# Experts' weights split tile by tile, router scores in column tiles, indirect stores without waits, new orders

**Profiler page.** One profiled execution on the slowest core, in us unless ns is written; L12 is line 12 of the kernel. 1 busy time (PEld: TensorE's weight loads), 2 busy tenths in 40 slices (PEclk: granted clock), 3 DMA queues, 4 the chain that ended last, 5 costly groups with the idle time before them and its releaser, 6 DMA issues. The chain is left out here.

```text
span 2667.6 us, 51259 instructions
## 1 busy us (share of the span) xinstructions
PE 2375.0 (89%) x17850; PEld 1645.5 (62%) x17850; DVE 1802.5 (68%) x5846; ACT 1355.4 (51%) x2419; POOL 903.3 (34%) x847
## 2 busy tenths in 40 slices
PE   4898999989999849999999994599999999999996
PEld 2465555556555528888988883345555555655554
DVE  4677787777776535454444443778888888888863
ACT  2465565655655413333333331156666666666664
POOL 1435554555543220000000003434445444444400
PEclk7899999999999969999999997699999999999998
DMA  5576666666665167778778763554445555444520
GB/s 151 177 215 207 212 212 210 212 204 208 206 183 151 48 224 260 286 278 284 255 278 288 245 236 123 166 153 141 136 128 147 153 162 160 135 136 128 151 81 17
DMA packets 259618, 490.09 MB, mean 184 GB/s; under 512 B 25608, under 2 KB 191240, under 8 KB 249416
## 3 DMA queue, kind: packets, MB, share of 16 engines
q1 hardware_dynamic: 241944, 435.10, 51.8%
q0 software_dynamic: 17456, 52.19, 5.6%
HBM read 299.51 MB, written 186.52 MB: 182 GB/s over the span
## 5 line engine op out<-in xcount | busy, mean ns | idle before, releaser
L951 ACT ACTIVATE a_pr<-a_bank 128x512 f32<-128x512 f32 (+1 forms) x1152 | 633.9, 573 | 437.1 <-PE a_bank L1395 408.0
L1251 DVE CUSTOM_DVE_ANT_0 a_junk<-a_bank,a_smask 128x256 bf16<-128x256 f32 (+3 forms) x1536 | 649.1, 463 | 179.3 <-PE a_bank L1495 123.6
L1864 PE MATMUL e_bank<-e_xh,e_under 128*128 128x512 f32 (+1 forms) x1248 | 362.0, 375 | 1.4 <-DVE e_xl L1840 1.4
L1539 PE MATMUL a_bank<-a_pr,a_va 128*32 128x256 f32 (+3 forms) x4096 | 333.4, 410 | 17.2 <-ACT a_pr L951 13.6
L1395 PE MATMUL a_bank<-a_mask,a_identb 128*128 128x512 bf16 (+2 forms) x1152 | 345.5, 300 | 0.0
L1495 PE MATMUL a_bank<-a_kst,a_qst 96*128 96x128 bf16 (+3 forms) x1024 | 257.3, 309 | 43.4 <-DVE a_nmax L1251 25.3
L1521 PE MATMUL a_bank<-a_qst,a_kst 98*128 98x512 bf16 (+3 forms) x1024 | 250.4, 302 | 5.1 <-ACT a_pr L951 3.5
L1864 PEld LDWEIGHTS e_bank<-e_xh,e_under 128*128 128x128 f32 x1248 | 222.5, 189 | 40.8 <-DVE e_xl L1840 1.8
L1751 POOL DMA_DIRECT2D results_dram<-e_yt x39 | 29.3, 751 | 611.5 <-DVE e_yt L1819 594.0
L1864 PE MATMUL e_bank<-e_xl,e_under 128*128 128x512 f32 (+1 forms) x624 | 233.5, 374 | 0.0
L1774 ACT ACTIVATE e_sa<-e_bank,e_b 128x512 f32<-128x512 f32 (+1 forms) x156 | 101.3, 650 | 248.3 <-PE e_bank L1864 225.0
(11 more groups left out here) (233 smaller groups left out, 5148.3 us busy)
## 6 DMA issues: line engine op xcount, KB each, us to landing
e_under<-ws_dram SPq DMA_DIRECT2D x39, 2048.0 KB, 8.8
a_parts_dram<-a_parts SPq DMA_DIRECT2D x224, 256.0 KB
e_under<-ws_dram SPq DMA_DIRECT2D x39, 1024.0 KB, 5.9
e_under<-a_parts_dram SPq DMA_DIRECT2D x96, 384.0 KB, 7.0
a_kst<-a_parts_dram SPq DMA_DIRECT2D x96, 384.0 KB, 7.3
a_parts_dram<-a_parts SPq DMA_DIRECT2D x32, 768.0 KB
ws_dram<-a_ws SPq DMA_DIRECT2D x24, 1024.0 KB
a_qst<-a_parts_dram SPq DMA_DIRECT2D x64, 384.0 KB, 4.1
```

What stands on the lines that cost most here:

```text
L951: nc.scalar.activation(pr[b][:, h:h + per, :], TB_[at % 2][:, 0:per * w].rearrange("p (h w) -> p h w", h=per), ACT.Exp, scale=scale).then_ ...
L1251: last = nc.vector.tensor_tensor_reduce(junk[:, at % 2, j * w:(j + 1) * w], SB_[at % 2][:, j * w:(j + 1) * w], smask[:, T - w:T], scale=-1 ...
L1539: last = nc.tensor.matmul(PVB[32 * j:32 * (j + 1), q0:q0 + w], va[i % 2][:, b, (g * HG + j) * VW:(g * HG + j) * VW + 32], pr[b][:, j, :], ...
L1864: last = nc.tensor.matmul(out[:, 0:s.columns], first(s.slot, low)[:, kc, col:col + P], x[s.slot][:, kc, 0:s.columns], start=(p == 0), stop ...
```

**Starting point.**

- time, median of 3 runs: 2661.7 us (2660.03 to 2670.12)
- the profiled execution: time, span: 2669.5 us, 2667.6 us
- busy time: PE, PEld, DVE, ACT, POOL: 2375.0, 1645.5, 1802.5, 1355.4, 903.3 us
- DMA moved, mean rate: 490.09 MB, 184 GB/s
- PE's longest wait at the change of the first stage to the second: 25.3 us, for the first tile's rows
- PE's waits for a maximum (`a_nmax` at line 1251), over the span: 71.8 us in 86
- PE busy in 960 to 1000 us and 1640 to 1680 us: 7.82 and 10.47 us of 40

**Reference program.**

```python
def _L0_ffn_ref(x, Wr, br, Wl1, bl1, Wl2, bl2, biases_N):
    D, H, N, K = (256, 512, 8, 2)
    scores_BSN = jnp.einsum('bsd,nd->bsn', x, Wr) + br
    w_BSN = jax.nn.softmax(scores_BSN, axis=-1)
    _, idx_BSK = jax.lax.top_k(scores_BSN + biases_N[None, None, :], K)
    val_BSK = jnp.take_along_axis(w_BSN, idx_BSK, axis=-1)
    val_BSK = val_BSK / jnp.sum(val_BSK, axis=-1, keepdims=True)
...
    h_NM2H = jnp.einsum('md,ndh->nmh', x_MD, Wl1) + bl1[:, None, :]
    a_NMH, b_NMH = (h_NM2H[..., :H], h_NM2H[..., H:])
    y_NMD = jnp.einsum('nmh,nhd->nmd', jax.nn.silu(a_NMH) * b_NMH, Wl2) + bl2[:, None, :]
...
x = L0_attn_x
x = x + _L0_attn_ref(_layernorm(x, axis=-1), L0_attn_Wqkv, L0_attn_Wout)
x = x + _L0_ffn_ref(_layernorm(x, axis=-1), ...)
x = x + _L1_attn_ref(_layernorm(x, axis=-1), ...)
x = x + _L1_ffn_ref(_layernorm(x, axis=-1), L1_ffn_weight)
```

**Modification.**

- The scores of the router are computed with the weights as the stationary side, 32 columns wide, in four column tiles (two chunks, two halves of the tokens); a copy on ScalarE (`scopy`) and a second product (`fold`) turn them and add the chunks. The products for a token's place among its expert's rows are gathered into six.
- The splitting of the experts' weights leaves the first attention; the experts' stage loads the weights as they are, and splits them for each tile: the first weights on ScalarE (four copies) and VectorE (four subtractions), the second on ScalarE (two copies) and GpSimd (two subtractions).
- Two waits ahead of each indirect store are gone, which held it back until a transfer and an activation were done.
- The high and low parts of the maxima, in both attentions, are made by three reductions in place of a cast and a subtraction.
- All order tables of both attentions have new numbers (cut to a few lines here).

```diff
--- before
+++ after
...
-        "turn2": (0.4488, 0.00273), "score": (0.6608, 0.00246), "exp2": (0.6953, 0.01414), "place": (0.7844, 0.00273),
-        "gates": (0.7214, 0.00557), "spots": (0.8174, 0.01468), "scatter": (-0.1442, 0.04986), "fetch0": (0.0593, 0.02034),
+        "y": (0.2612, 0.00924), "turn2": (0.5633, 0.00168), "score": (0.603, 0.25237), "scopy": (0.6185, 0.00163),
+        "fold": (0.6606, 0.0016), "exp2": (0.8172, 0.00104), "place": (0.9081, 0.00249), "gates": (0.744, 0.0148),
...
                     put(i, "score", ("score", o))
+                    put(i, "scopy", ("scopy", o))
+                    put(i, "fold", ("fold", o))
                     put(i, "exp2", ("exp2", o))
...
             if routed:
-                for n in range(2):
-                    if 0 <= 2 * i + n < NE * NW // WCOLS:
-                        for what in ("fetch", "high", "rest", "keep"):
-                            put(i, what + str(n), (what, 2 * i + n))
                 if i == B:
...
             for st in order_of("SP"):
-                if st[0] == "fetch":
-                    j = st[1]
-                    e, c = divmod(j, NW // WCOLS)
-                    src = w1_d[e][:, c, :] if c < KC else w2_d[e].rearrange("p c n -> p (c n)")
-                    sp.wait_ge(ws_stored, 16 * j)
-                    sp.dma_start(ws[:, 1, :], src).then_inc(ws_loaded, 16)
-                elif st[0] == "keep":
-                    j = st[1]
-                    e, c = divmod(j, NW // WCOLS)
-                    sp.wait_ge(rest_done, j + 1)
-                    sp.dma_start(ws_d[e][:, :, c * WCOLS:(c + 1) * WCOLS], ws[:, :, :]).then_inc(ws_stored, 16)
-                elif st[0] == "pads":
+                if st[0] == "pads":
                     sp.wait_ge(counted_rows, 1)
-                    zeros = ws[:, 0, 0:D].unsqueeze(1).broadcast_to([P, 2 * NT, D])
+                    zeros = blank[:, :].unsqueeze(1).broadcast_to([P, 2 * NT, D])
                     for e in range(NE):
...
             for st in order_of("POOL"):
-                if st[0] == "rest":
-                    j = st[1]
-                    pool.wait_ge(high_done, j + 1)
-                    nc.gpsimd.tensor_tensor(ws[:, 1, :].bitcast(F32R), ws[:, 1, :], ws[:, 0, :], ALU.subtract)\
-                        .then_inc(rest_done, 1)
-                elif st[0] == "aggr":
+                if st[0] == "aggr":
                     m = st[1]
...
                         pool.wait_ge(padded, 16 * NE)
-                    if r + 3 < B:
-                        pool.wait_ge(stack_loaded[(r + 3) % 2][NG - 1], 32 * ((r + 3) // 2 + 1))
-                    pool.wait_ge(exp_done, exps_before[st])
                     pool.indirect_dma_start(
...
             for st in order_of("ACT"):
-                if st[0] == "high":
-                    j = st[1]
-                    act.wait_ge(ws_loaded, 16 * (j + 1))
-                    nc.scalar.copy(ws[:, 0, :].bitcast(F32R), ws[:, 1, :]).then_inc(high_done, 1)
-                elif st[0] == "norm":
+                if st[0] == "norm":
                     m, t = st[1:]
...
                         nc.scalar.copy(oh[:, c, :], WB[c][:, :]).then_inc(turn2_high, 1)
+                elif st[0] == "scopy":
+                    r = st[1]
+                    act.wait_ge(scored, r + 1)
+                    if r:
+                        act.wait_ge(bank_full[0], bank_use["score", r - 1] + 1)
+                    nc.scalar.copy(by_chunk[:, :], WB[0][:, 0:T // 2]).then_inc(score_copied, 1)
                 elif st[0] == "exp2":
...
             dve.wait_ge(wl_done, 1)
+            if routed:
+                dve.wait_ge(ident_loaded, 16)
+                by_tile = ident[:, :].rearrange("p (c n e) -> p c n e", c=KC, n=2)
+                nc.vector.tensor_tensor(fold[:, :, :], by_tile[:, 0, :, 0:NE], by_tile[:, 1, :, 0:NE], ALU.add)\
+                    .then_inc(fold_made, 1)
             for st in order_of("DVE"):
...
                         dve.wait_ge(bank_full[0], bank_use["score", r] + 1)
-                        nc.vector.tensor_tensor(sc[:, :, :], WB[0][:, 0:NT * NE].rearrange("p (t e) -> p t e", e=NE),
-                                                brb[:, :].unsqueeze(1).broadcast_to([P, NT, NE]), ALU.add)\
+                        nc.vector.tensor_tensor(sc[:, :, :].rearrange("p (n b) e -> p n b e", n=2),
+                                                WB[0][:, T // 2:T // 2 + NT * NE].rearrange("p (b n e) -> p n b e", b=2, n=2),
+                                                brb[:, :].unsqueeze(1).unsqueeze(1).broadcast_to([P, 2, 2, NE]), ALU.add)\
                             .then_inc(bank_free[0], 1)
...
                     heads = nmax[:, :, half * H // 2:(half + 1) * H // 2]
-                    nc.vector.tensor_copy(nparts[half][:, :, 0, :], heads).then_inc(nhigh_done, 1)
+                    exact = "high and low part of a maximum, two terms of one row each in the products"
+                    with nc.allow_low_precision(reason=exact):
+                        nc.vector.tensor_reduce(nparts[half][:, :, 0, :], heads.unsqueeze(3), AX.X, ALU.max)\
+                            .then_inc(nhigh_done, 1)
                     dve.wait_ge(nhigh_done, 2 * s + half + 1)
-                    nc.vector.tensor_tensor(nparts[half][:, :, 1, :], heads, nparts[half][:, :, 0, :], ALU.subtract)\
-                        .then_inc(nparts_done, 1)
+                    nc.vector.tensor_reduce(maxima[:, 1, :, half * H // 2:(half + 1) * H // 2],
+                                            nparts[half][:, :, 0, :].unsqueeze(3), AX.X, ALU.max, negate=True)\
+                        .then_inc(nback_done, 1)
+                    dve.wait_ge(nback_done, 2 * s + half + 1)
+                    both = maxima[:, :, :, half * H // 2:(half + 1) * H // 2].rearrange("p n t h -> p t h n")
+                    with nc.allow_low_precision(reason=exact):
+                        nc.vector.tensor_reduce(nparts[half][:, :, 1, :], both, AX.X, ALU.add).then_inc(nparts_done, 1)
                 elif st[0] == "scale":
...
                         pe.wait_ge(bank_free[n], bank_use[st])
-                    for t in range(NT):
-                        for c in range(KC):
-                            last = nc.tensor.matmul(WB[0][:, t * NE:(t + 1) * NE], ot[:, c, t * P:(t + 1) * P],
-                                                    wr[:, c, :], start=(c == 0), stop=(c == KC - 1))
+                    for c in range(KC):
+                        for n in range(2):
+                            j = 2 * c + n
+                            last = nc.tensor.matmul(WB[0][32 * j:32 * (j + 1), 0:T // 2], wr[:, c, :],
+                                                    ot[:, c, n * T // 2:(n + 1) * T // 2],
+                                                    start=True, stop=True, skip_group_check=True)
+                    last.then_inc(scored, 1)
+                elif st[0] == "fold":
+                    r = st[1]
+                    if r == 0:
+                        pe.wait_ge(fold_made, 1)
+                    pe.wait_ge(score_copied, r + 1)
+                    for b in range(2):
+                        last = nc.tensor.matmul(WB[0][:, T // 2 + 2 * b * NE:T // 2 + 2 * (b + 1) * NE],
+                                                by_chunk[:, b * P:(b + 1) * P], fold[:, :, :], start=True, stop=True)
                     last.then_inc(bank_full[0], 1)
...
                     pe.wait_ge(chosen_done, r + 1)
-                    for t in range(NT + 1):
-                        out = WB[1][:, t * NE:(t + 1) * NE]
-                        for b in range(t):
-                            last = nc.tensor.matmul(out, ones[:, :], chosen[:, b, :], start=(b == 0), stop=(b == NT - 1))
-                        if t < NT:
-                            last = nc.tensor.matmul(out, before[:, :], chosen[:, t, :], start=(t == 0), stop=True)
-                    last.then_inc(bank_full[1], 1)
+                    later = WB[1][:, 0:(NT + 1) * NE].rearrange("p (t e) -> p t e", e=NE)
+                    nc.tensor.matmul(later[:, 0], before[:, :], chosen[:, 0, :], start=True, stop=True)
+                    for b in range(NT):
+                        nc.tensor.matmul(later[:, b + 1:NT + 1], ones[:, :],
+                                         chosen[:, b, :].unsqueeze(1).broadcast_to([P, NT - b, NE]),
+                                         start=(b == 0), stop=False, skip_group_check=True)
+                    nc.tensor.matmul(later[:, 1:NT], before[:, :], chosen[:, 1:NT, :],
+                                     start=False, stop=True, skip_group_check=True).then_inc(bank_full[1], 1)
                 elif st[0] == "last":
...
         under = sb("under", [P, 4 * NW])
-        w = [under[:, i * 2 * NW:(i + 1) * 2 * NW].rearrange("p (l n) -> p l n", l=2) for i in range(2)]
+        raw = [under[:, i * NW:(i + 1) * NW] for i in range(2)]
```

(126 more changed lines are left out.)

74 lines of the change are left out of this document (18 added, 56 removed), and 228 rows, old and new, of tables (EDGES, PLACES).

**Outcome.** Change in run time: -2.8%.

The changed kernel takes 2592.21 us (median of 8 runs, 2588.67 to 2599.20), the kernel before took 2670.32 us in the same comparison: a ratio of 0.9715, 95% interval 0.9696 to 0.9734. It is faster by 78 us.

The account below looks back on a forecast made before the run. TensorE was taken to bound the first attention and the experts. Gains of 32 us (scores and places), 8 (cast and splits) and 5 (second attention's orders, stage changes) sum to 45, giving 2617 us, between 2575 and 2655.

Parts of the forecast that it names:

- the shorter scores and places: First attention, TensorE's own instructions: scores save about 1.7 us and places 0.8 us per batch, 40 us in all, 32 counted.
- the splits and the cast: Without the maxima's cast and the 24 splits on ACT and POOL, waits between engines shrink by 8 us.
- the second attention: New orders in that stage, counted together with the two changes of stage: 5 us gained.
- the changes of the stages: The two passages from stage to stage, counted in the 5 us with the second attention's new orders.
- the experts, put at nothing: Experts' stage: no change; ACT gains 3.5 and DVE 2.6 us per tile of about 17 us, with room on both.
- The rival story: Experts' stage: PE waits 582 + 644 ns in each of 39 tiles, 48 us; about 2690 us; chance of slower 0.08.
- halving the DMA traffic: Experts' stage: halving the weights' traffic frees nothing that PE waits for, with the DMA share at 0.76.

**Why the prediction was right in the sum and wrong in its terms.**

The forecast was 2617 us, 45 below the 2661.7 known then, with a range from 2575 to 2655, and 2592 us lies in it. (In the comparison the kernel before took 2670.3 us, so the gain was 78.) The direction and the place were right: the first attention gains, TensorE bounds it, and nothing that the change adds to the other engines stops TensorE among the experts for long. But the sum of 45 us was made of the wrong terms. What it named came to 27 us for the shorter scores and places (it counted 32), 6.7 us for the splits and the cast (it counted 8) and 3 us for the second attention (it counted 5, with the changes of the stages); the experts, put at nothing, lost 19 us. That makes 18 us. The other 59 of the 77 us between the profiled executions came from two things that had no term, the new orders of the first attention and the stores without waits. That the time fell into the range is in good part luck.

**The main cause is the new order of the first attention, a term that the prediction put at nothing.** Its 5 us were for the orders of the second attention and the changes of stage. With the new tables of the first attention alone put into the kernel whose weights' splits had already moved, that stage fell from 991.5 to 946.0 us: 45.5 us without a changed instruction, about half of the 92.7 us that the stage gives. The medians say the same: the kernel with the splits moved took 12.9 us more than the kernel before, and with the new tables 43.4 us less (each beside the kernel before on its own chip). Where the traces can be compared, with the stores free as well and the same products on TensorE, the step from old to new orders is 982.5 to 932.8 us, and the gain is idle time of TensorE: 56.3 us of 600 with the old orders, 23.5 with the new ones, above all the products that stood waiting for exponentials. The profile before had shown what was there to be won: 17.7 us of idle PE in 200 (182.29 busy), 4.8 in a turn of 53.8 us. Over 16 turns this is 77 us, and the changed kernel has 30 left (23.4 us idle in 600, at 48.2 us a turn). The prediction let the waits shrink by 8 us, for the cast and the splits; that term was about right, and the orders' share of the waits is what was missing beside it.

**The stores without waits count with the shorter scores.** The prediction did not speak of them. Removing the two waits brought 9.0 us under the old orders; under the new orders it brought 13.2 us with the old scores (946.0 to 932.8 us) and 35.9 with the new ones (941.4 to 905.5); some 3 us of either may be due to the second chip, on which the two kernels with the waits ran. So the orders hardly need the free stores, but the scores do: they were worth 27.3 us with free stores and, together with the reductions, 4.6 us with the waits in place (946.0 to 941.4). With the waits a turn took 50.8 us with the old scores and 50.6 with the new ones, so something other than TensorE's own products set it. GpSimd stood at the stores for 158 us of 600 there, for a transfer or an activation, but also for 111.5 us in the changed kernel, for the rows' numbers; that this is what set the turn was argued and not shown. The shares depend on the sequence in which one adds them: splits out 6.7 us, new orders 45.5, stores freed 13.2, scores 27.3 make the 92.7, and with the scores ahead of the stores these two are 4.6 and 35.9.

**The shorter scores: right mechanism, size too large.** The prediction took 2.5 us per turn, 40 in all, and counted 32. With the old scores and places put back, the changed kernel took 27.3 us more in that stage, 1.7 per turn. The price was too high: it multiplied 16 weight loads by their mean of 192 ns to 3.1 us, while the same row has them busy for 21.4 us in eleven turns, 1.95 us per turn, because the records overlap. But the overlapped time is no better price. From the start of these products to the start of what follows them, scores and places take 2.1 us of TensorE per turn before and 1.2 with the fold after, 0.9 less; the other 0.8 us of the measured 1.7 was not traced.

**The experts' stage was put at no change and lost 19 us.** It took 626.5 us before and 644.8 to 646.8 in all eight kernels with the weights split tile by tile. With the splits moved as the only change it lost 19.6 us, so they are the cause. The rival story, that TensorE would wait for split weights in each of 39 tiles and lose 48 us, did not happen: the waits that came new, for VectorE's gate products, were 5.8 us in 4. The larger part is the products themselves: TensorE's busy time in the stage rose from 622.3 to 634.8 us, and the 1704 output products take 284 ns in place of 278, which is 10 us. Why they do was not tried. That halving the DMA traffic would free nothing was right: the DMA share fell from 0.74 to 0.46 in that stage, and PE had not waited for it.

**The second attention: two effects that cancel.** It moved by 3 us. With its old orders but the three reductions it took 1024.1 and 1026.0 us in two runs, against 1039.8 with the new orders; with the new orders and the old cast it took 1053.3. With the old orders and the old cast it took 1042.9 to 1049.8 us in four. So the reductions gave 14 to 20 us there, and the new orders of that stage took 8 to 15 back (1053.3 against some 1045 with the old cast, 1039.8 against 1025 with the reductions). The smaller figure of either pair rests on the one run with the old cast and the new orders, and the 8 us are near what chance does; over the whole kernel that run was 9 us slower than the changed one. The prediction had looked for the cast's gain in the first attention, where the cast looked worst (817 ns). There the run with the cast put back took no longer at all (902.7 against 905.5 us), and moving the splits, which alone brought the cast in 200 to 800 us down to 404 ns, gave 6.7 us.

**What to carry to other kernels.**

In a pipeline whose engines run fixed queues, first add up how long the bounding engine stands idle in a turn: that is what another order can give, and it may be more than all the instructions one shortens. Count times mean overprices instructions whose records overlap (2.5 us per turn forecast, 1.7 measured), and their place in the timeline can underprice them (0.9); put them back and measure. Do that with the other parts of the change in place and without them: here the shorter scores were worth 27 us with the stores free and less than 5 with the stores' waits. A new order must be judged stage by stage; here the same change gained 45 us with one stage's tables and lost some 8 to 15 with another's.

**What the runs showed of the hardware.**

In the kernel before, between 200 and 800 us, a cast of only 32 columns took 817 ns and the subtraction behind it 192 ns; over the whole span the two took 451 and 602 ns. The reductions that replace them took 179 to 221 ns. With only the weights' splitting moved away from GpSimd in that stretch, the cast took 404 ns there, and 430 ns when it was put back into the changed kernel. The Trainium skill, in "SBUF — State Buffer", section "Who interferes with whom", says that copies and casts in a two-port mode and two-input operations can block against GpSimd on the ports that the two engines share, and that a reduction on this chip never does. The rows agree with that; that the port is the cause was not shown by a run of its own.

The 256-column products of the experts' outputs got slower (276 ns median before, 283 ns in all eight kernels whose weights' parts were made by other engines beside them and no longer came by DMA). In the changed kernel the 256-column hidden products got slower as well (means of 280 to 285 and 277 to 282 ns), while the 512-column ones did not (396 to 394 and 396 to 390 ns). No run tells whether the place of the weights in memory or the engines' writing beside it does that.
